# A new order in the gate choice, and every second down projection of batch 1 as three fp32r products

## What was changed

GpSimd's work is put in another order; it has nothing left between the addition of the bias to batch 1's x and the end of batch 0's choice; batch 0's gate tile is cleared by ScalarE instead. On TensorE, the residual products of batch 0 (`add_x`) come behind the shifts of batch 1, batch 1's value products behind its denominators, both halves of `up(2)` ahead of the gate transposes, the first projection ahead of the values' weights, and one warm-up matmul goes. On ScalarE, the clip of step 6 comes ahead of the scalings of batch 1. For the even steps 16 to 28 (`THREE`), w2 and sg are split in high and low fp32r parts (ScalarE rounds, VectorE subtracts), and `down` becomes three fp32r products. ScalarE takes the clip of steps 20, 24 and 28 (`LATE`) from VectorE. The declarations of the new tiles and semaphores are left out, and so is a new placement of some tiles in memory.

```diff
@@ -48,7 +48,7 @@
 E = 16
 I = 128
 K = 4
-WARM = (9, 1)
+WARM = 9
 TOP = 8
 SCALE = 1.0 / float(HD) ** 0.5
 EPS = 1e-5
@@ -80,11 +80,13 @@
 NORM_STEPS = ((0, 0, T // 2), (0, T // 2, T), (1, 0, T))
 STEPS = B * E
 RING = 8
-ON_SCALAR = (0, 2, 3, 4, 6, 7, 10, 11)
+ON_SCALAR = (0, 2, 3, 4, 6, 7, 10, 11, 20, 24, 28)
 ON_VECTOR = tuple(n for n in range(STEPS) if n not in ON_SCALAR)
 HALVES = (slice(0, N // 2), slice(N // 2, N))
 SHIFTS = (0, 1, 3, 2, 4, 5, 6, 7)
 GH, GH2, GL = SQ, 2 * SQ, 3 * SQ
+LATE = tuple(n for n in ON_SCALAR if n > E)
+THREE = tuple(range(E, STEPS - 3, 2))
 Q = 4
 QUADS = E // Q
 
@@ -268,6 +278,8 @@
 
         def w1_of(tensor, e):
             return tensor[:, e * W1:(e + 1) * W1]
+
+        w2_even = w2_sb[:].rearrange("i (k h) d -> i k h d", h=2)[:, :, 0]
 
         def gates_count(n):
             return 16 * (n // RING + (1 if n % RING >= len(GB) else 0))
@@ -328,6 +340,7 @@
         def _(pool):
             nc.gpsimd.memset(half[:], -0.5).then_inc(half_set, 1)
             nc.gpsimd.memset(b2_sb[:], 0.0).then_inc(b2_set, 1)
+            nc.gpsimd.memset(zero[:], 0.0).then_inc(zero_set, 1)
             nc.gpsimd.memset(two_l[:], 2.0 * LIMIT).then_inc(two_l_set, 1)
             nc.gpsimd.memset(euler[:], 2.718281828459045).then_inc(euler_set, 1)
             pool.wait_ge(half_set, 1)
@@ -409,6 +422,7 @@
             pool.wait_ge(wgh_made, 1)
             nc.gpsimd.tensor_tensor(wgs[:, E:2 * E], par("wg"), wgs[:, 0:E].bitcast(FP32),
                                     ALU.subtract).then_inc(wgl_made, 1)
+            add_bias(2)
             power_12(0)
             power_12(1)
             pool.wait_ge(b1_in, 16)
@@ -416,23 +430,20 @@
             nc.gpsimd.tensor_scalar(lmb[:], b1_sb[:, E:2 * E], -1.0, LIMIT, ALU.mult, ALU.add).then_inc(lmb_made, 1)
             for e in range(4):
                 split(e)
-            add_bias(2)
-            pool.wait_ge(shifted_psum, B * G)
-            for b in range(B):
-                nc.gpsimd.memset(gate[:, b], 0.0).then_inc(gate_set, 1)
+            pool.wait_ge(gate_made, 1)
             pool.wait_ge(b2_in, 48)
             nc.gpsimd.tensor_copy(b2x[:], b2_sb[:]).then_inc(b2x_made, 1)
             pool.wait_ge(b2x_made, 1)
             nc.gpsimd.tensor_tensor(b2x[GH2:GH2 + E], b2_sb[GH2:GH2 + E], b2x[GH2:GH2 + E].bitcast(FP32),
                                     ALU.subtract).then_inc(b2x_made, 1)
             pool.wait_ge(b2x_made, 2)
-            pool.wait_ge(gate_made, 1)
             for e in range(4, 7):
                 split(e)
             power_1(0)
             for e in range(7, 12):
                 split(e)
 
+            nc.gpsimd.memset(gate[:, 1], 0.0).then_inc(gate_set, 1)
             power_12(2)
             pool.wait_ge(r12_made, len(NORM_STEPS))
             nc.gpsimd.tensor_tensor(mr12[:], mv2[:, 1, :, 0], r12[:, 1], ALU.mult).then_inc(mr12_made, 1)
@@ -667,11 +678,30 @@
                 nc.vector.scalar_tensor_tensor(sg[n % NS][:], ge[n % NS][:], GELU_AT_LIMIT, pg[n % 2][:],
                                                ALU.min, ALU.mult).then_inc(sg_made, 1)
 
+            def low_down(h):
+                dve.wait_ge(w2h_made, h + 1)
+                at = slice(h * Q, (h + 1) * Q)
+                nc.vector.tensor_tensor(w2l[:, at], w2_even[:, at], w2h[:, at].bitcast(FP32), ALU.subtract
+                                        ).then_inc(w2l_made, 1)
+
+            def low_product(n):
+                i = THREE.index(n)
+                dve.wait_ge(sgh_made, i + 1)
+                if i >= 2:
+                    dve.wait_ge(down_done, THREE[i - 2] + 1)
+                nc.vector.tensor_tensor(sgl[i % 2][:], sg[n % NS][:], sgh[i % 2][:].bitcast(FP32),
+                                        ALU.subtract).then_inc(sgl_made, 1)
+
             def step(n):
                 if n in ON_VECTOR:
                     upper(n)
+                if n - 1 in LATE:
+                    gated(n - 1)
                 product(n - 1)
-                gated(n)
+                if n - 2 in THREE:
+                    low_product(n - 2)
+                if n not in LATE:
+                    gated(n)
 
             nc.vector.memset(warm[:], 0.0).then_inc(warm_set, 1)
             moments(0, 0, 2)
@@ -721,8 +751,10 @@
             base_variances(1)
             step(4)
             step(5)
+            low_down(0)
             step(6)
             low_part(2)
+            low_down(1)
             step(7)
             step(8)
             choose(1)
@@ -838,20 +870,44 @@
 
             def upper(n):
 
-                i = ON_SCALAR.index(n)
+                below(n)
+                above(n)
+
+            def below(n):
                 act.wait_ge(hb_psum, n + 1)
                 if n >= NS:
                     act.wait_ge(pg_made, n - NS + 1)
                 nc.scalar.activation(bt[n % NS][:], HB[n % 2][:], ACT.Relu, bias=lmb[:, n % E:n % E + 1],
                                      scale=-1.0).then_inc(below_made, 1)
-                act.wait_ge(below_made, i + 1)
+
+            def above(n):
+                act.wait_ge(below_made, ON_SCALAR.index(n) + 1)
                 nc.scalar.activation(bt[n % NS][:], bt[n % NS][:], ACT.Relu, bias=two_l[:], scale=-1.0
                                      ).then_inc(above_made, 1)
 
+            def high_down(h):
+                act.wait_ge(ov_psum, B)
+                act.wait_ge(den_psum, 3)
+                act.wait_ge(w2_in[2 * h], 16)
+                act.wait_ge(w2_in[2 * h + 1], 16)
+                at = slice(h * Q, (h + 1) * Q)
+                nc.scalar.copy(w2h[:, at], w2_even[:, at]).then_inc(w2h_made, 1)
+
+            def high_product(n):
+                i = THREE.index(n)
+                act.wait_ge(sg_made, n + 1)
+                if i >= 2:
+                    act.wait_ge(down_done, THREE[i - 2] + 1)
+                nc.scalar.copy(sgh[i % 2][:], sg[n % NS][:]).then_inc(sgh_made, 1)
+
             def step(n):
+                if n in ON_SCALAR and n > E:
+                    upper(n)
                 activate(n)
-                if n in ON_SCALAR:
+                if n in ON_SCALAR and n < E:
                     upper(n)
+                if n - 1 in THREE:
+                    high_product(n - 1)
 
             act.wait_ge(pk_in, 16)
             project_out(0)
@@ -866,6 +922,9 @@
                 exponential(n)
             for e in range(4):
                 high_half(e)
+            act.wait_ge(zero_set, 1)
+            act.wait_ge(scores_psum, B)
+            nc.scalar.copy(gate[:, 0], zero[:].unsqueeze(2).to_broadcast([P, T, P])).then_inc(gate_set, 1)
             exponential(4)
             exponential(5)
             exponential(6)
@@ -883,19 +942,23 @@
             act.wait_ge(b1_in, 16)
             act.wait_ge(lmb_made, 1)
             act.wait_ge(two_l_set, 1)
-            upper(0)
+            below(0)
             choice(0)
             nc.scalar.preload_act_table(ACT.Gelu_apprx_sigmoid)
             activate(0)
+            above(0)
             activate(1)
             gates(0)
             high_half(14)
             high_half(15)
             for n in range(2, 6):
                 step(n)
+            upper(6)
+            high_down(0)
+            high_down(1)
             renormalise_1(0, 2)
             renormalise_1(2, T)
-            step(6)
+            activate(6)
             high_part(2)
             step(7)
             step(8)
@@ -1145,24 +1208,35 @@
                 b, e = divmod(n, E)
                 if b == 0 and e % Q == 0:
                     pe.wait_ge(w2_in[e // Q], 16)
+                if n in THREE:
+                    i = THREE.index(n)
+                    pe.wait_ge(w2l_made, e // (2 * Q) + 1)
+                    pe.wait_ge(sgh_made, i + 1)
+                    nc.tensor.matmul(ACC[b][:], w2h[:, e // 2], sgh[i % 2][:], start=False, stop=False,
+                                     skip_group_check=True)
+                    nc.tensor.matmul(ACC[b][:], w2l[:, e // 2], sgh[i % 2][:], start=False, stop=False,
+                                     skip_group_check=True)
+                    pe.wait_ge(sgl_made, i + 1)
+                    nc.tensor.matmul(ACC[b][:], w2h[:, e // 2], sgl[i % 2][:], start=False, stop=False,
+                                     skip_group_check=True).then_inc(down_done, 1)
+                    return
                 pe.wait_ge(sg_made, n + 1)
                 nc.tensor.matmul(ACC[b][:], w2_sb[:, e], sg[n % NS][:], start=False, stop=last,
                                  skip_group_check=True).then_inc(down_done, 1)
 
 
             pe.wait_ge(warm_set, 1)
-            warm_up(WARM[0], 5)
+            warm_up(WARM, 5)
             pe.wait_ge(ctx_in, 16)
             nc.tensor.matmul(KVP[0][:, 0:B * KV], cpar("wkT"), cpar("ctxT"), start=True,
                              stop=True).then_inc(kv_psum, 1)
+            pe.wait_ge(pk_in, 16)
+            project(0)
             pe.wait_ge(ctx4_made, 1)
```

(32 more changed lines are left out.)

## The program it belongs to

```python
x = x + xattn(layernorm(x), ctx)          # 16 heads of 8, softmax over 32 keys, output projection, biases
y0 = layernorm(x)
xn = y0 * rsqrt(mean(y0 * y0) + EPS) * norm_scale
logits = xn @ wg + bg                     # 16 experts
vals, idx = top_k(logits, 4)
gate_full = scatter(softmax(vals), idx)   # zero for the other twelve
for e in range(16):
    h = xn @ w1[e] + b1[e]                # 128 x 256, even columns a, odd columns b
    a = minimum(h[..., ::2], 7.0)
    b = clip(h[..., 1::2], -7.0, 7.0)
    s = a * sigmoid(1.702 * a) * (b + 1.0)
    t += gate_full[:, e] * (s @ w2[e] + b2[e])
out = x + y0 + t
```

## Baseline

| what | value |
|---|---|
| time, median of 3 | 111.05 us (110.85 to 111.1) |
| time of the profiled execution, its span | 111.11 us, 109.3 us |
| granted TensorE clock over the span | 1.00 |
| TensorE busy | 102.4 us, 94% |
| VectorE busy | 92.7 us, 85% |
| ScalarE busy | 57.4 us, 53% |
| GpSimd busy | 40.5 us, 37% |
| chain that ended last | PE 70%, DVE 13%, POOL 5%, ACT 5% |

### Its profile

How to read it: one execution, slowest core, us unless ns; L and a number is a source line. 1 busy time by engine, 2 the same in 40 slices (tenths; PEclk the granted TensorE clock), 3 DMA queues, 4 the chain that set the end, 5 groups by cost and what they waited for, 6 DMA issues and landing times.

```text
span 109.3 us, 1521 instructions
## 1 busy us (share of the span) xinstructions
PE 102.4 (94%) x427; PEld 65.1 (60%) x428; DVE 92.7 (85%) x221; ACT 57.4 (53%) x108; POOL 40.5 (37%) x62
## 2 busy tenths in 40 slices
PE   5989999979899999899999999999999999999980
PEld 2563454458284866577666766666667666666640
DVE  0798998997999999478999999988887888888871
ACT  4233685997959581995489624319422532224300
POOL 1474999399479909990450000004000000000000
DMA  3899991000001798403200008995254320000002
GB/s 102 267 223 288 293 332 32 3 0 0 0 0 51 256 316 283 163 33 103 67 0 3 0 20 252 300 286 190 109 197 124 106 64 0 0 0 0 0 0 96
DMA packets 8759, 12.46 MB, mean 114 GB/s; under 512 B 1120, under 2 KB 4240, under 8 KB 8752
## 3 DMA queue, kind: packets, MB, share of 16 engines
q1 hardware_dynamic: 8464, 12.08, 36.0%
q10 hardware_dynamic: 288, 0.30, 0.8%
HBM read 11.79 MB, written 0.59 MB: 113 GB/s over the span
## 4 chain that ended last, share of the span: by engine, by line
PE 70%; DVE 13%; POOL 5%; ACT 5%; issue 4%; DVEq 0%; POOLq 0%; ACTq 0%
PE bank L1149 21%; PE bank L1109 11%; PE bank L1110 10%; PE bank L1113 10%; PE bank L929 4%; POOL w1l L365 3%; PE bank L974 3%; PE bank L962 2%; DVE pg L653 2%; ACT w1h L816 2%; PE bank L953 2%; POOL r L371 1%; PE bank L980 1%; PE bank L1008 1%; PE bank L995 1%
## 5 line engine op out<-in xcount | busy, mean ns | idle before, releaser
L836 ACT ACTIVATE ge<-bank,b_sb 128x512 f32<-128x512 f32 x32 | 21.8, 684 | 27.7 <-PE bank L1113 27.6
L1109 PE MATMUL bank<-xh,w1h 128*128 128x512 f32 x64 | 34.3, 537 | 0.4 <-POOL w1l L365 0.4
L1149 PE MATMUL bank<-sg,w_sb 128*128 128x512 f32 x62 | 31.5, 594 | 0.0
L1110 PE MATMUL bank<-xh,w1l 128*128 128x512 f32 x64 | 25.4, 397 | 0.0
L1113 PE MATMUL bank<-xlo,w1h 128*128 128x512 f32 x64 | 25.3, 396 | 0.0
L667 DVE SCALAR_TENSOR_TENSOR sg<-ge,pg 128x512 f32<-128x512 f32 x31 | 22.4, 723 | 0.3
L640 DVE TENSOR_SCALAR bt<-bank,b1p 128x512 f32<-128x512 f32 x24 | 17.9, 748 | 4.5 <-PE bank L1113 4.5
L1109 PEld LDWEIGHTS bank<-xh,w1h 128*128 128x128 f32 x64 | 12.1, 188 | 8.2 <-DVE bt L640 3.1
L1110 PEld LDWEIGHTS bank<-xh,w1l 128*128 128x128 f32 x64 | 12.1, 189 | 6.5 <-issue 4.8
L657 DVE SCALAR_TENSOR_TENSOR pg<-bt,gates 128x512 f32<-128x512 f32 x23 | 15.7, 683 | 0.0
L1149 PEld LDWEIGHTS bank<-sg,w_sb 128*128 128x128 f32 x62 | 11.5, 188 | 4.3 <-issue 1.4
(11 more groups left out here) (124 smaller groups left out, 122.9 us busy)
## 6 DMA issues: line engine op xcount, KB each, us to landing
gates<-gate_rows SPq DMA_DIRECT2D x29, 256.0 KB, 4.1
w_sb<-in_w SPq DMA_DIRECT2D x4, 512.0 KB, 5.9
w_sb<-in_w SPq DMA_DIRECT2D x4, 256.0 KB, 6.2
x_sb<-in_x SPq DMA_DIRECT2D x1, 256.0 KB, 3.5
out<-o_sb SPq DMA_DIRECT2D x1, 256.0 KB, 3.5
out<-o_sb SPq DMA_DIRECT2D x2, 128.0 KB, 1.8
cx<-in_ctx ACTq DMA_DIRECT2D x1, 160.0 KB, 3.3
pk<-in_first SPq DMA_DIRECT2D x1, 148.5 KB, 2.9
```

The source lines that it names most:

```text
L836: nc.scalar.activation(ge[n % NS][:], HA[n % 2][:], ACT.Gelu_apprx_sigmoid, bias=b1_sb[:, n % E:n % E + 1]).then_inc(ge_made, 1)
L1109: nc.tensor.matmul(dst[:], high, xh[:, b], start=True, stop=False)
L1110: nc.tensor.matmul(dst[:], low, xh[:, b], start=False, stop=False)
L1149: nc.tensor.matmul(ACC[b][:], w2_sb[:, e], sg[n % NS][:], start=False, stop=last, skip_group_check=True).then_inc(down_done, 1)
```

## Measured

The kernel now needs 0.56% less time.

The kernel takes 110.53 us (median of 6, 110.39 to 110.64) against 111.07 us before (median of 6): ratio 0.9944, 95% interval 0.9921 to 0.9968. It is faster by 0.54 us, a quarter of what was forecast. Its profiled execution took 110.39 us with a span of 107.9 us.

The account below looks back on a forecast made before the run. TensorE was taken to bound the kernel from about 24 us to the end; 0.6 (choice) + 0.4 (clip) + 1.1 (conversions) = 2.1 us off 111.05 us gave 108.95 us, 8 times in 10 between 108.2 and 110.2 us.

Parts of the forecast that it names:

- The choice: Batch 0's gate choice: silent GpSimd speeds td by 0.8 us, TensorE's 0.53 us gate wait closes; 0.6 us counted.
- the displaced values: Batch 1's values, moved from before the gates to ahead of the new normalisation's first transposes, expected 0.5 us later.
- The clip: Step 8's 0.42 us wait on TensorE closes once ScalarE clips step 6 first: 0.4 us.
- The seven conversions: Batch 1 down products: three fp32r products, 0.70 us against 0.86 us, save 0.16 us in each of seven steps: 1.1 us.
- The way to the other side: Late low parts cost TensorE some 0.3 us in each of seven steps, early gains lost: 111.5 us; chance of slower 0.07.

Follow-up runs that it names:

- ScalarE padded: The kernel after with 24 more instructions on ScalarE that only wait for a long-set semaphore, ahead of steps 24 to 31: 110.20 us.
- VectorE padded: The kernel after with 24 more instructions on VectorE that only wait for a long-set semaphore, ahead of the first moments: 110.25 us.
- both padded: The kernel after with 24 more waiting instructions on ScalarE (steps 24 to 31) and 24 on VectorE (ahead of the first moments): 109.92 us.

## Looking back

### Why the prediction was right in its direction and wrong in its size

The forecast was 2.1 us faster, 108.95 us, 8 times in 10 between 108.2 and 110.2 us; measured were 0.54 us faster, 110.53 us. The main cause of the measured outcome, taken apart: the new order of the work, alone, took 1.1 us off (110.04 us with the three-product part taken out, against 111.14 us for the kernel before), and the three-product part (three fp32r products in place of an fp32 product in seven down steps, with the splits and the clips on ScalarE that belong to it) gave 0.49 us of it back, where the prediction had it gain 1.1 us. It gained 0.3 us inside the span and cost 0.7 us outside, in what the time has beyond the span. Term by term:

- **The choice, forecast 0.6 us: 0.2 us.** The prediction had td, the first subtraction of the gate choice, fall by 0.8 us with GpSimd silent, and the wait for the gates close. Its parts were read rightly. td fell from 1.02 to 0.18 us, the displaced values put the first logits' end and up(0) 0.55 us later (forecast 0.5 us), the wait for the gates closed, and up(3) started 0.9 us earlier. The step that failed is counting what TensorE's new order brings ahead of up(3) as gain to the end. Behind up(3) TensorE waits for VectorE's first sg, and waited 0.60 us for it now; up(4) began 0.19 us earlier. VectorE had gained 0.45 us there, of which 0.27 us went where sg took 0.96 instead of 0.69 us: with GpSimd's work moved behind the choice, a split of w1 (w1l, 128x256) now ran over the first 0.41 us of sg, and in the kernel before it had ended. For td, the two traces show the same in reverse: 1.02 us while GpSimd added the bias from 25.68 to 26.99 us, 0.18 us with GpSimd idle. In both cases VectorE's instruction had two SBUF inputs. Two products by the gates in the trace of the kernel after, both beside splits of w1, differ as well: 0.68 us with the gates in PSUM (at 36.47 us), 1.22 us with them in SBUF (at 38.32 us). But an sg at 37.67 us, with two SBUF inputs and beside splits too, took 0.72 us, so that no rule is shown. Beside GpSimd's powers, which read 4 elements a partition, there is no slowing in the one case read: sg in the kernel before took 0.69 us with 0.56 us of it beside one. None of this was tried alone.
- **The clip, forecast 0.4 us: 0.5 us.** The prediction had the wait of step 8 close once ScalarE clips step 6 ahead of the scalings. up(8) moved from 0.19 us earlier (up(4)) to 0.67 us earlier, and its wait of 0.42 us is gone. The name in the wait (GpSimd's w1l) was rightly set aside for ScalarE's clip, which ended just ahead; fifteen of GpSimd's splits had ended by then, not twelve, and step 8's was among the first nine.
- **The seven conversions, forecast 1.1 us: 0.3 us in the span.** The prediction took seven times 0.16 us off TensorE and held that VectorE's idle time leaves room. Their price on TensorE was right: 0.70 against 0.86 us, 1.01 us over the six that lie between up(14) and up(31). The step that failed is that VectorE has room. The sum left out the low parts of w2, 1.93 us on VectorE between 43 and 49 us: VectorE then ran without idle time, the clip of step 9 and an sg behind the choice of batch 1 came 0.54 us later, and TensorE lost 0.27 us to each. The first of these low parts took 1.23 us beside GpSimd's splits, the second 0.70 us. And the room in batch 1 was an average; at the end, the low part of step 28 made the last products late. Counting from the start of up(31) to the last sum, the kernel took 4.78 us against 4.58 us, though a seventh conversion of 0.16 us lies in it; with step 28 left as it was, it took 4.58 us. (That kernel took 109.94 us, 0.59 us less than after, but some 0.4 us of it lie outside the span.)
- **What wasn't in the sum: 0.7 us outside the span.** The prediction took what the span loses for what the time loses. The three-product part adds 27 records on ScalarE (156 to 183) and 11 on VectorE (306 to 317), and with them each engine's next transfer of instructions falls just behind the end of the program, by an estimate from the counts of records. The time exceeds the span by 2.47 us instead of 1.78 us; with 24 idle instructions more on ScalarE by 2.14 us, on VectorE by 2.11 us, on both by 1.79 us, and that last kernel took 109.92 us. That the 0.7 us hang on the number of instructions on these two engines is shown, since idle instructions alone take them away; that the transfers are the way is the reading that fits. This and the conversions' 0.8 us in the span are the largest misses. The rival that the remainder varies by chance fell for these kernels: no execution strayed by over 0.1 us from its kernel's middle in any of them. In one other kernel, with the clip of step 30 on ScalarE too and two transfers behind the end in its trace, it varied from 1.92 to 2.37 us over four executions, so that the price of such a transfer, if it is what the time goes to, isn't a fixed one.

Check of the whole: 0.2 + 0.5 + 0.3 = 1.0 us, with 0.2 us of small shifts from up(8) to up(14) and 0.2 us in batch 1, which the new order shows without the part as well and whose causes stay open, 1.4 us in the span; less 0.7 us makes 0.7 us between the profiled executions, 0.54 us between the medians.

The way to the other side that the prediction named, low parts late in each of seven steps, didn't occur: VectorE was late, but for w2 and at the end.

### What to carry to other kernels

When work moves from the busiest engine to one with idle time, ask of each added operation which wait stands next behind it on that engine, the one-time preparations and the last step above all. The average idle time of a stretch answers neither. Work that is moved out of one critical stretch lands in another: look what it runs beside there, as the split beside sg here, which took 0.96 us instead of 0.69 us.

Compare the time with the span before and after a change; their difference moved from 1.78 to 2.47 us here. If it moved, look for transfers of instructions near the end. Here 48 idle instructions, put where the engines wait anyway, left none behind the end of the span in the trace, and the time fell by 0.6 us.

### What the runs showed of the hardware

Inside the span, the kernel after has seven transfers of instructions, four on q14 and three on q8, and a median span of 108.0 us. With ScalarE padded there were eight and 108.0 us, with VectorE padded eight and 108.1 us, with both padded nine and 108.1 us.

The remainder of these four kernels in their profiled executions was 2.47, 2.14, 2.11 and 1.79 us. By the record counts, two, one, one and none of the transfers of ScalarE and VectorE come behind the end of the program in them; that makes about 0.35 us for each, an estimate from these remainders. In the traces themselves one, one, none and none lie behind the end of the span. The amount isn't fixed: with two there in its trace, the kernel with the clip of step 30 on ScalarE had 1.92 to 2.37 us.

With ScalarE padded, the two transfers taken for ScalarE's began behind its records 66 and 194, 128 apart, and brought 8 KB each. The three on q8 brought 0.05 MB together, some 16 KB each; whose they are isn't shown.
